# Grouped attention in a new group order, with earlier minima and unread products among the first scores

## Chip, cores and metric

The kernel runs on the eight cores of one Trainium2 chip. Each core gets all 1024 tokens, rolled so that its own block of 128 comes first, and the same weights, and writes the 128 rows of its block. The cores don't talk to each other. The time is the device time of the slowest core, in microseconds.

## The reference

A hybrid layer on x of 1 x 1024 x 512 in f32:

```python
x = x + attn_a(layernorm(x))     # convolution, blocks of 128 tokens, 16 heads, causal softmax
x = x + ffn(layernorm(x))        # top 16 of 64 experts of rank 16
x = x + attn_b(layernorm(x))     # the stage of this change
x = x + ffn(layernorm(x))
```

attn_b is grouped attention over all tokens: 32 query heads, 8 groups of 4 with one key and value head each, heads of 16:

```python
q = (x @ q_w.T + q_b)            # 32 heads of 16
k = (x @ k_w.T + k_b)            # 8 heads of 16, each repeated for 4 query heads
v = (x @ v_w.T + v_b)
attn = einsum('bhqd,bhkd->bhqk', q, k * scale)
m = max(attn, axis=-1); p = exp2(attn - m); p = p / sum(p)
out = einsum('bhqk,bhkd->bhqd', p, v) @ o_w.T + o_b
```

## The kernel before

The program goes through convolution and block attention, a first ffn, the grouped attention (`phase_gqa`) and a tail for the core's own block (`phase_own_tail`). Each phase writes the order of each engine's work out by hand, and semaphores join the engines. In the grouped attention a core has 128 queries of its own and 1024 keys.

The scores are computed twice. First as S, with queries in the output's partitions, to find each query's maximum: `score(m)` (TensorE, L1349) multiplies a query head j of group g by 512 of the keys (half h), 64 rows deep, and `maximum(m)` (VectorE, L1540) reduces it. `scores` lists these 64 products: first half 0 of groups 0 and 1 (8 products, `FIRST`), then their half 1 (8 products), then groups 2 to 7 with 8 each. S rotates over three banks (`RING`), so `score(m)` waits for `maximum(m - 3)`. When a group's eight are done, `both_halves` (two small VectorE operations, L1548 and L1549) takes the minimum of the negated maxima of the two halves, one maximum late, and `low_part` (L1553) its remainder, another maximum late. `turn_maxima` (TensorE, L1360) turns them into rows, and `max_row_out` (ScalarE, L1466, four small activations) writes these into spare rows of the query operand, so that the second product has the maximum already subtracted.

Second as E, with keys in the partitions: `key_scores(e)` (TensorE, L1369), a product of 128 keys with the four heads' queries of a group, 64 rows deep and 512 columns wide; 8 per group, 64 in all. ScalarE takes the exponential (L1509), again over three banks. After every four of them `mix` (L1381) multiplies the values by the exponentials, four products in four column strips, into `mix_ps`. After two mixes ScalarE copies the sum out (`mixed_out`, L1474), `turn_mix` (L1393) turns it back to queries in partitions, and VectorE adds up (`sums`, L1560), inverts and normalises (L1566, L1571) into the output tile. The turns of maxima and of the mix share one bank, `turn_ps`, so a turn of maxima waits for the sums of the mix before.

Even groups lie in rows 0 to 63 of the operands `q_op` and `k_op`, odd groups in rows 64 to 127 (`op_rows(g)`); groups 2p and 2p + 1 form pair p. The operands are made by selection products: `pick_queries` (L1328), `pick_keys(i)` (L1337), each copied out by ScalarE (`picked_out`, L1453 and L1458).

Order on TensorE: projections of keys and values (`project`, L26 to L28), with scores 0 to 5 among those of the second half, then scores 6 and 7, then a loop over steps t: `score(t + 8)` while there are any; a `pick_keys` in steps 0, 1, 3, 5, 6 (`PICK_AT`); `turn_values(1)` in step 1; `turn_maxima(n)` three scores after group n's last; from step 9 on (`LEAD`) `key_scores(t - 9)`, and in their turn `mix` and `turn_mix`. ScalarE and VectorE run through the same steps in order. Since a score product runs nine steps and eight products ahead of the key product, the two of one step belong to groups two apart, in one step of eight three apart.

`keep_running` (L31, its product at L36) multiplies the identity by itself into a bank that nobody reads; it stands before the stage and in the tail.

Of the kernel before, what the change touches and what calls it, by code (L numbers as in the profile page):

```python
# [5 lines left out]
F32 = mybir.dt.float32  # L6
F32R = mybir.dt.float32r
BF16 = mybir.dt.bfloat16
ALU = mybir.AluOpType
ACT = mybir.ActivationFunctionType  # L10
AX_X = mybir.AxisListType.X

P = 128
# [17 lines left out]
def keep_running(pe, core, bank, n):  # L31

    for _ in range(n):
        pe.matmul(bank[:, 0:P], core.ident[:, :], core.ident[:, :], start=True, stop=True, skip_group_check=True)  # L36


class Core:
# [23 lines left out]
    def sem(self, name):  # L63

        self.phase_sems.append(self.nc.alloc_semaphore(name=name))
        return self.phase_sems[-1]
# [1061 lines left out]
HEADS, GROUPS, DH = 32, 8, 16  # L1128
PER = HEADS // GROUPS
# [8 lines left out]
ROWS, MAX_ROW = 64, 32  # L1138
PRODUCTS = ((0, 0, 0), (1, 0, 1), (3, 1, 0))
EARLY = 2  # L1140
# [2 lines left out]
KEY_PICKS = ((0, 0), (0, 1), (1, 0), (1, 1), (0, 2), (1, 2), (0, 3), (1, 3))  # L1143


def op_rows(g):
    return slice(ROWS * (g % 2), ROWS * (g % 2) + ROWS)

# [8 lines left out]
def phase_gqa(core, scope, b, d, loaded, first_xT):  # L1157
# [8 lines left out]
    q_op = sb("q_op", [P, PER, PAIRS_G, P], F32R)  # L1166
    values = sb("v", [P, tiles, GROUPS, 32])
    neg_part = sb("neg_part", [P, GROUPS, PER, 2])
# [7 lines left out]
    own_head = sb("own_head", [P, PER])  # L1176
# [4 lines left out]
    S_ps, mix_ps = bank_a[0:3], bank_a[3]  # L1181
    E_ps, turn_ps = bank_b[0:3], bank_b[3]
# [18 lines left out]
    UNITS, QUAD, RING = tiles, 4, 3  # L1201

    LEAD, PICK_AT = 9, (0, 1, 3, 5, 6)
# [1 line left out]
    MIX_LAG, TURN_LAG, MAX_LAG = 2, 5, 3  # L1205
    EXPS = GROUPS * UNITS

    first_scores = [(g, j, 0) for g in range(EARLY) for j in range(PER)]
    FIRST = len(first_scores)
    scores = first_scores + [(g, j, h) for g in range(GROUPS) for j in range(PER) for h in range(2) if g >= EARLY or h]  # L1210
    ended = [max(m for m, (g, _, _) in enumerate(scores) if g == n) + 1 for n in range(GROUPS)]
    SCALE = 0.25 * LN2
    prob = sb("prob", [P, SLOTS, HALF])
    neg_max = sb("neg_max", [P, 2, PER])
    max_parts = sb("max_parts", [P, 2, 2, PER], F32R)
# [4 lines left out]
    min_ready, max_row_ready = sem("min_ready"), sem("max_row_ready")  # L1220
# [1 line left out]
    mix_turned, inv_ready, o_ready, sel_ready = sem("mix_turned"), sem("inv_ready"), sem("o_ready"), sem("sel_ready")  # L1222
    ob_loaded, x_biased = sem("ob_loaded"), sem("x_biased")

    max_rows = lambda n: slice(ROWS * (n % 2) + MAX_ROW, ROWS * (n % 2) + MAX_ROW + 2 * PER)
    max_step = lambda n: ended[n] + MAX_LAG
    max_exp = lambda n: max_step(n) - FIRST - LEAD
    mix_step = lambda n: FIRST + LEAD + UNITS * (n + 1) + MIX_LAG + TURN_LAG
# [9 lines left out]
    with nc.Block() as block:  # L1238
# [43 lines left out]
        def _(pe):  # L1282
# [9 lines left out]
            def project(u, between=((),) * 4, at_third=None):  # L1292

                w, h = units[u]
                if h:
                    pe.wait_ge(ln.lo_ready, 4)
                pe.wait_ge(w_lo_ready, w + 1)
                if u >= 2:

                    pe.wait_ge(*((lo_ready, 1) if w == K else (hi_ready, 2)))  # L1300
                for k in range(dk):
                    last = parts_matmul(pe, out_ps[u % 2][:, :], (w_hi[:, w, k, :], w_lo[:, w, k, :]),
                                        columns(k, h), start=(k == 0), stop=(k == dk - 1))
                    for m in between[k]:
                        score(m)
                    if k == 2 and at_third is not None:
                        at_third()
                last.then_inc(projected, 1)
# [30 lines left out]
                last.then_inc(picked, 1)  # L1339

            def score(m):
                g, j, h = scores[m]
                if m == 0:
                    pe.wait_ge(ln.lo_ready, 4)
                if j == 0:
                    pe.wait_ge(op_ready, 4 + KEY_PICKS.index((h, g // 2)) + 1)
                if m >= RING:
                    pe.wait_ge(part_ready, m - RING + 1)
                pe.matmul(S_ps[m % RING][:, :], q_op[op_rows(g), j, g // 2, :],  # L1349
                          k_op[op_rows(g), g // 2, tokens(h)], start=True, stop=True).then_inc(scored, 1)  # L1350

            def turn_maxima(n):
                if n == 0:
                    pe.wait_ge(v_ready, 2)
                pe.wait_ge(max_ready, n + 1)
                if n >= 1:
                    pe.wait_ge(max_row_ready, n)
                if mixes_before(n) > 0:
                    pe.wait_ge(sum_ready, mixes_before(n))
                pe.matmul(turn_ps[max_rows(n), 0:P], max_parts[:, n % 2, :, :].bitcast(F32).rearrange("p r j -> p (r j)"),  # L1360
                          core.ident[:, :], start=True, stop=True, skip_group_check=True).then_inc(max_turned, 1)

            def key_scores(e):
                g, u = e // UNITS, e % UNITS
                if u == 0:
                    pe.wait_ge(max_row_ready, g + 1)
                if e >= RING:
                    pe.wait_ge(exp_ready, e - RING + 1)
                pe.matmul(E_ps[e % RING][:, :].rearrange("p (j t) -> p j t", t=P),  # L1369
                          k_op[op_rows(g), g // 2, u * P:(u + 1) * P], q_op[op_rows(g), :, g // 2, :],  # L1370
                          start=True, stop=True).then_inc(keyed, 1)

            def mix(quad):
                n, second = quad // 2, quad % 2
                if quad == 0:
                    pe.wait_ge(v_ready, 2)
                pe.wait_ge(exp_ready, QUAD * (quad + 1))
                if n >= 1 and not second:
                    pe.wait_ge(mixT_ready, n)
                for i in range(QUAD):  # L1380
                    last = pe.matmul(mix_ps[32 * i:32 * i + 32, :], values[:, QUAD * second + i, n, :],  # L1381
                                     prob[:, (QUAD * quad + i) % SLOTS, :], start=not second, stop=bool(second),
                                     skip_group_check=True)
                last.then_inc(mixed, 1)
# [28 lines left out]
            score(3)  # L1413
            project(3, ((4,), (5,), (), ()), lambda: pick_keys(2))
            score(6)
            score(7)
            for t in range(EXPS + LEAD):
                m = t + FIRST
                if m < len(scores):
                    score(m)  # L1420
                if t in PICK_AT:
                    pick_keys(3 + PICK_AT.index(t))
                if t == 1:
                    turn_values(1)
                for n in range(GROUPS):
                    if m == max_step(n):
                        turn_maxima(n)
                e = t - LEAD
                if e == 0:
                    pe.wait_ge(op_ready, 12)  # L1430
                if e >= 0:
                    key_scores(e)
                    if mix_after(e) >= 0:
                        mix(mix_after(e))
                    if turn_after(e) >= 0:
                        turn_mix(turn_after(e))
# [5 lines left out]
        def _(act):  # L1442
# [18 lines left out]
            def max_row_out(n):  # L1461
                act.wait_ge(max_turned, n + 1)
                if n == 0:
                    act.wait_ge(sel_ready, 1)
                for j in range(PER):
                    last = act.activation(q_op[max_rows(n), j, n // 2, :], turn_ps[max_rows(n), 0:P], ACT.Copy,  # L1466
                                          scale=own_head[max_rows(n), j:j + 1])
                last.then_inc(max_row_ready, 1)

            def mixed_out(n):  # L1470
# [44 lines left out]
        def _(dve):  # L1515
# [19 lines left out]
                   .then_inc(lo_ready, 1)  # L1535

            def maximum(m):
                g, j, h = scores[m]
                dve.wait_ge(scored, m + 1)
                dve.tensor_reduce(neg_part[:, g, j, h:h + 1], S_ps[m % RING][:, :], AX_X, ALU.max, negate=True)\  # L1540
                   .then_inc(part_ready, 1)

            def both_halves(n):
# [23 lines left out]

            def normalise(n):
                dve.wait_ge(inv_ready, n + 1)
                out = b["o"][:, PER * DH * n:PER * DH * (n + 1)].rearrange("p (j e) -> p j e", e=DH)  # L1570
                dve.tensor_tensor(out, total[:, :, 0:DH], bcast(den_inv[:, n % 2, :], DH), ALU.mult).then_inc(o_ready, 1)  # L1571

            own = slice(OWN * P, (OWN + 1) * P)
# [9 lines left out]
            for t in range(EXPS + LEAD + 4):  # L1583
                m = t + FIRST
                if m < len(scores):
                    maximum(m)
                if t == 1:
                    unit(3)
                for step, lag in ((low_part, 1), (both_halves, 0)):
                    for n in range(GROUPS):  # L1590
                        if m == ended[n] + lag:
                            step(n)
                for lag, step in enumerate((sums, invert, normalise)):
                    e = t - LEAD - lag - 1
                    if 0 <= e < EXPS and turn_after(e) >= 0:
                        step(turn_after(e))
# [228 lines left out]
```

## Time and profile before

| | |
|---|---|
| time, median of 3 runs | 455.29 us (454.49 to 455.34) |
| time of the profiled execution | 454.82 us |
| its span on the slowest core (core 3) | 453.0 us |
| spans of the eight cores | 438.8 to 453.0 us |
| TensorE busy | 411.2 us (91%) |
| weight loads busy | 286.9 us (63%) |
| VectorE busy | 250.9 us (55%) |
| ScalarE busy | 201.1 us (44%) |
| GpSimd busy | 106.4 us (23%) |

The grouped attention's scores start at 333 us and its last turn of the mix is at 421.6 us of the slowest core's span; the tail ends at 453.0. The granted clock is TensorE's, as a share of 2.4 GHz: 1.00 is 2.4, 0.50 is 1.2 GHz. Start times in a timeline are more useful than durations, since TensorE works on several products at a time and the ends of matmuls are modelled.

### The profile page before, as it was taken

How to read it: one execution, taken by the hardware profiler on the slowest of the kernel's cores; microseconds unless marked ns; L12 is line 12 of the kernel's file. 1: busy time of each engine (PE TensorE's matmuls, PEld its weight loads, DVE VectorE, ACT ScalarE, POOL GpSimd, SP SyncE). 2: the span in 40 equal slices, each digit the busy share in tenths (PEclk: the TensorE clock that was granted, in tenths of full speed). 3: DMA queues.
4: the chain of work that ended last, by engine and by line, in shares of the span. 5: the costliest groups of instructions: out<-in, count | busy, mean ns of one | idle time of the engine just before them, and what ended most of it. 6: DMA issues, size and time to landing. Idle time of an engine off the chain costs nothing. (4 is left out here: it accounts for less than half of the span.)

```text
span 453.0 us, 6235 instructions; the slowest of 8 cores (438.8 to 453.0 us)
## 1 busy us (share of the span) xinstructions
PE 411.2 (91%) x2170; PEld 286.9 (63%) x2170; DVE 250.9 (55%) x738; ACT 201.1 (44%) x545; POOL 106.4 (23%) x104
## 2 busy tenths in 40 slices
PE   0899999989999986687899999999999999999896
PEld 0588777756777665565688788877854444443552
DVE  3837313976666566459842544554957634771240
ACT  1611001078888775634622122332445745788220
POOL 0836403633333232209552000000800000000000
PEclk9999999999999999798999999999999655999999
DMA  7950001900000000004000000000300000000000
GB/s 202 312 163 0 0 1 31 325 29 1 2 1 2 1 2 1 0 3 139 0 0 1 1 2 0 0 1 0 117 1 0 1 0 0 2 0 0 1 1 23
DMA packets 9342, 15.51 MB, mean 34 GB/s; under 512 B 1104, under 2 KB 4688, under 8 KB 9312
## 3 DMA queue, kind: packets, MB, share of 16 engines
q1 hardware_dynamic: 8992, 14.56, 10.4%
q10 hardware_dynamic: 320, 0.56, 0.5%
q8 instruction: 17, 0.28, 0.2%
q14 instruction: 13, 0.11, 0.1%
HBM read 14.86 MB, written 0.26 MB: 33 GB/s over the span
## 5 line engine op out<-in xcount | busy, mean ns | idle before, releaser
L615 ACT ACTIVATE a_prob<-a_prob,a_neg_max 128x128 f32<-128x128 f32 x128 | 49.9, 392 | 36.1 <-DVE a_neg_max L680 36.1
L1540 DVE TENSOR_REDUCE g_neg_part<-bank 128x1 f32<-128x512 f32 x64 | 42.4, 686 | 27.3 <-PE bank L1349 27.1
L504 POOL TENSOR_TENSOR a_prob<-a_prob,a_row_inv 128x512 f32<-128x512 f32 x32 | 33.3, 1040 | 70.2 <-DVE a_row_inv L687 70.2
L1509 ACT ACTIVATE g_prob<-g_b 128x512 f32<-128x512 f32 x64 | 36.1, 603 | 19.1 <-PE g_b L1369 18.7
L978 ACT COPY f_h_sb<-f_up 128x512 f32<-128x512 f32 x16 | 9.4, 588 | 53.6 <-PE f_up L28 53.6
L1369 PE MATMUL g_b<-g_q_op,g_k_op 64*128 64x512 f32 x64 | 31.5, 507 | 1.8 <-ACT g_prob L1509 1.2
L1349 PE MATMUL bank<-g_k_op,g_q_op 64*128 64x512 f32 x64 | 31.5, 513 | 0.0
L26 PE MATMUL c_conv<-c_ln_xT_hi,conv_lo 128*128 128x512 f32 x72 | 29.9, 416 | 0.9 <-DVE c_ln_xT_lo L210 0.9
L680 DVE CUSTOM_DVE_ANT_0 a_prob<-bank,a_mask 128x128 f32<-128x128 f32 x128 | 29.2, 285 | 2.3 <-PE bank L532 2.3
L27 PE MATMUL c_conv<-c_ln_xT_lo,conv_hi 128*128 128x512 f32 x72 | 29.3, 407 | 0.0
L28 PE MATMUL c_conv<-c_ln_xT_hi,conv_hi 128*128 128x512 f32 x72 | 29.3, 407 | 0.0
L542 PE MATMUL a_T<-ident,a_prob 128*128 128x128 f32 x128 | 20.7, 286 | 7.0 <-ACT a_probT L623 6.2
L26 PE MATMUL bank<-f_b_hi,f_hg_lo 128*128 128x512 f32 x64 | 25.5, 399 | 0.5 <-DVE f_hg_lo L912 0.3
L1349 PEld LDWEIGHTS bank<-g_k_op,g_q_op 64*128 64x128 f32 x64 | 13.6, 221 | 19.3 <-issue 13.6
L28 PE MATMUL bank<-f_b_hi,f_hg_hi 128*128 128x512 f32 x64 | 25.3, 396 | 0.0
L27 PE MATMUL bank<-f_b_lo,f_hg_hi 128*128 128x512 f32 x64 | 25.3, 395 | 0.0
L542 PEld LDWEIGHTS a_T<-ident,a_prob 128*128 128x128 f32 x128 | 15.0, 145 | 15.6 <-issue 12.5
L615 ACT ACTIVATION_READ_ACCUMULATOR a_prob<-a_prob,a_neg_max 128x1 f32 x128 | 24.2, 189 | 0.0
L907 DVE TENSOR_TENSOR f_hg<-f_spread_ps,f_h_sb 128x512 f32<-128x512 f32 x16 | 11.0, 690 | 23.6 <-issue 15.3
L1369 PEld LDWEIGHTS g_b<-g_q_op,g_k_op 64*128 64x128 f32 x64 | 14.0, 223 | 12.5 <-ACT g_prob L1509 8.8
L1381 PE MATMUL bank<-g_prob,g_v 128*32 128x512 f32 x128 | 21.4, 747 | 0.2
L912 DVE TENSOR_TENSOR f_hg_lo<-f_hg,f_hg_hi 128x512 fp32r<-128x512 f32 x16 | 11.4, 711 | 17.5 <-ACT f_hg_hi L986 17.5
(296 smaller groups left out, 942.7 us busy)
## 6 DMA issues: line engine op xcount, KB each, us to landing
raw<-in_conv_w SPq DMA_DIRECT2D x3, 768.0 KB, 13.1
raw<-in_AT SPq DMA_DIRECT2D x1, 2048.0 KB, 11.8
raw<-in_Bm SPq DMA_DIRECT2D x1, 2048.0 KB, 16.7
x<-in_x SPq DMA_DIRECT2D x6, 256.0 KB, 13.4
gqa_raw<-in_qwT SPq DMA_DIRECT2D x1, 1024.0 KB, 5.6
b_ow<-in_owT SPq DMA_DIRECT2D x1, 1024.0 KB, 5.9
x<-in_x ACTq DMA_DIRECT2D x2, 256.0 KB, 6.1
raw<-in_wq SPq DMA_DIRECT2D x1, 512.0 KB, 11.3
```

The source lines that it names most:

```text
L26: pe.matmul(out, stationary[1], moving[0], start=start, stop=False)
L27: pe.matmul(out, stationary[0], moving[1], start=False, stop=False)
L28: return pe.matmul(out, stationary[0], moving[0], start=False, stop=stop)
L504: pool.tensor_tensor(p, p, bcast(row_inv[:, n, :], P), ALU.mult).then_inc(prob_ready, 1)
L542: last = pe.transpose(T_ps[:, t], prob[:, n % RING, t], core.ident[:, :])
L615: last = act.activation(p, p, ACT.Exp, bias=neg_max[:, n, j:j + 1], scale=-1.0, accum_out=row_sum[:, n, j:j + 1])
L680: last = dve.tensor_tensor_reduce(out=prob[:, n % RING, t], in0=S_ps[n % BANKS][:, t], in1=mask[:, :], scale=-1.0, scalar=3e38, op0=ALU.ad ...
L1349: pe.matmul(S_ps[m % RING][:, :], q_op[op_rows(g), j, g // 2, :], k_op[op_rows(g), g // 2, tokens(h)], start=True, stop=True).then_inc(sco ...
L1369: pe.matmul(E_ps[e % RING][:, :].rearrange("p (j t) -> p j t", t=P), k_op[op_rows(g), g // 2, u * P:(u + 1) * P], q_op[op_rows(g), :, g // ...
L1381: last = pe.matmul(mix_ps[32 * i:32 * i + 32, :], values[:, QUAD * second + i, n, :], prob[:, (QUAD * quad + i) % SLOTS, :], start=not sec ...
L1509: act.activation(prob[:, e % SLOTS, :], E_ps[e % RING][:, :], ACT.Exp, scale=SCALE).then_inc(exp_ready, 1)
L1540: dve.tensor_reduce(neg_part[:, g, j, h:h + 1], S_ps[m % RING][:, :], AX_X, ALU.max, negate=True)\
```

## The change

It has three parts, all in `phase_gqa`. The groups are worked on in the order 0 2 1 3 4 6 5 7: what was group n becomes place n in the order, and operand rows, values and output columns are addressed with `ORDER[n]`. The minima of a group are taken right after its last maximum, and the low part one maximum later, each one maximum sooner than before. And `keep_running` is called among the first scores: two unread products between scores 6 and 7, then in steps 0 to 8 one where the step has a `pick_keys` and two where it has none: 15 in all, 13 of them in the loop.

```diff
+ORDER = (0, 2, 1, 3, 4, 6, 5, 7)
...
             def score(m):
-                g, j, h = scores[m]
+                n, j, h = scores[m]
+                g = ORDER[n]
...
-                pe.matmul(turn_ps[max_rows(n), 0:P], max_parts[:, n % 2, :, :].bitcast(F32).rearrange("p r j -> p (r j)"),
+                pe.matmul(turn_ps[max_rows(ORDER[n]), 0:P], max_parts[:, n % 2, :, :].bitcast(F32).rearrange("p r j -> p (r j)"),
...
             def key_scores(e):
-                g, u = e // UNITS, e % UNITS
+                n, u = e // UNITS, e % UNITS
+                g = ORDER[n]
                 if u == 0:
-                    pe.wait_ge(max_row_ready, g + 1)
+                    pe.wait_ge(max_row_ready, n + 1)
...
-                    last = pe.matmul(mix_ps[32 * i:32 * i + 32, :], values[:, QUAD * second + i, n, :],
+                    last = pe.matmul(mix_ps[32 * i:32 * i + 32, :], values[:, QUAD * second + i, ORDER[n], :],
...
             score(6)
+            keep_running(pe, core, E_ps[0], 2)
             score(7)
             for t in range(EXPS + LEAD):
                 m = t + FIRST
                 if m < len(scores):
                     score(m)
+                if t < LEAD:
+
+                    keep_running(pe, core, E_ps[0], 1 if t in PICK_AT else 2)
                 if t in PICK_AT:
                     pick_keys(3 + PICK_AT.index(t))
...
                 for j in range(PER):
-                    last = act.activation(q_op[max_rows(n), j, n // 2, :], turn_ps[max_rows(n), 0:P], ACT.Copy,
-                                          scale=own_head[max_rows(n), j:j + 1])
+                    last = act.activation(q_op[max_rows(g), j, g // 2, :], turn_ps[max_rows(g), 0:P], ACT.Copy,
+                                          scale=own_head[max_rows(g), j:j + 1])
...
-                out = b["o"][:, PER * DH * n:PER * DH * (n + 1)].rearrange("p (j e) -> p j e", e=DH)
+                g = ORDER[n]
+                out = b["o"][:, PER * DH * g:PER * DH * (g + 1)].rearrange("p (j e) -> p j e", e=DH)
...
-                for step, lag in ((low_part, 1), (both_halves, 0)):
+                for step, lag in ((low_part, 0), (both_halves, -1)):
```

## Rows read from the trace of the kernel before

**Rows 1.** Per core: span from first to last instruction, mean granted clock.

```profile
core 3: 453.0 us, clock 0.955
...
core 7: 438.8 us, clock 0.983
```

**Rows 2.** The page's clock line: 40 slices of 11.3 us, in tenths.

```profile
PEclk9999999999999999798999999999999655999999
```

**Rows 3.** Stretches, core 3: length, engines' busy us, clock, DMA share, GB/s.

```profile
350.00:355.00 5.00, 3.96 (x14) 1.91 (x14) 4.72 (x11) 4.92 (x12) 0.00 (x0) 0.88 0.00 0
...
380.00:385.00 5.00, 5.00 (x19) 1.98 (x18) 2.22 (x5) 2.20 (x4) 0.00 (x0) 0.55 0.00 0
```

**Rows 4.** The same view of core 7.

```profile
345.00:350.00 5.00, 4.35 (x15) 2.38 (x15) 4.09 (x10) 4.64 (x10) 0.00 (x0) 0.88 0.00 0
350.00:355.00 5.00, 5.00 (x17) 1.90 (x16) 2.59 (x4) 3.34 (x8) 0.00 (x0) 0.50 0.01 3
355.00:360.00 5.00, 4.68 (x23) 2.49 (x24) 3.26 (x8) 3.66 (x9) 0.00 (x0) 0.93 0.00 0
```

**Rows 5.** Timeline of TensorE: start, us, instruction [idle before]; first scores, unread products.

```profile
342.50 0.76 PE L1349 MATMUL bank<-g_k_op,g_q_op 64*128 64x512 f32 x3
343.19 0.50 PE L1337 MATMUL g_b<-g_kT_hi,g_pick 128*128 128x512 f32 x1
343.53 0.40 PE L1337 MATMUL g_b<-g_kT_lo,g_pick 128*128 128x512 f32 x1
343.86 0.49 PE L1349 MATMUL bank<-g_k_op,g_q_op 64*128 64x512 f32 x1
344.28 0.50 PE L1337 MATMUL bank<-g_kT_hi,g_pick 128*128 128x512 f32 x1
...
349.54 0.39 PE L1360 MATMUL g_b<-ident,g_max_parts 128*8 128x128 f32 x2
...
351.22 0.47 PE L1369 MATMUL g_b<-g_q_op,g_k_op 64*128 64x512 f32 x1 [0.64 <-ACT g_q_op L1466]
...
428.61 2.84 PE L36 MATMUL t_xT_ps<-ident 128*128 128x128 f32 x24
```

**Rows 6.** Timeline of TensorE, core 3, a group at half clock.

```profile
371.00 1.12 PE L1393 MATMUL g_b<-ident,g_mixT 128*128 128x128 f32 x4
...
378.17 0.62 PE L1369 MATMUL g_b<-g_q_op,g_k_op 64*128 64x512 f32 x1
378.60 0.62 PE L1349 MATMUL bank<-g_k_op,g_q_op 64*128 64x512 f32 x1
...
383.88 0.94 PE L1393 MATMUL g_b<-ident,g_mixT 128*128 128x128 f32 x4
```

**Rows 7.** Timeline of core 3, a group at full clock, with one maximum and one exponential.

```profile
391.31 0.50 PE L1349 MATMUL bank<-g_k_op,g_q_op 64*128 64x512 f32 x1
391.31 0.50 PE L1369 MATMUL g_b<-g_q_op,g_k_op 64*128 64x512 f32 x1
391.75 0.66 PE L1393 MATMUL g_b<-ident,g_mixT 128*128 128x128 f32 x4
...
394.12 0.38 PE L1360 MATMUL g_b<-ident,g_max_parts 128*8 128x128 f32 x2 [0.37 <-DVE g_total L1560]
...
395.85 0.50 PE L1349 MATMUL bank<-g_k_op,g_q_op 64*128 64x512 f32 x1
...
396.39 2.48 DVE L1540 TENSOR_REDUCE g_neg_part<-bank 128x1 f32<-128x512 f32 x4 [1.02 <-PE bank L1349]
...
396.62 0.60 ACT L1509 ACTIVATE g_prob<-g_b 128x512 f32<-128x512 f32 x1 [0.34 <-PE g_b L1369]
...
397.58 0.39 PE L1369 MATMUL g_b<-g_q_op,g_k_op 64*128 64x512 f32 x1
397.90 1.06 PE L1381 MATMUL bank<-g_prob,g_v 128*32 128x512 f32 x8
...
399.33 0.66 PE L1393 MATMUL g_b<-ident,g_mixT 128*128 128x128 f32 x4
```

More of the change, by code:

```diff
@@ L1206, in phase_gqa @@
     EXPS = GROUPS * UNITS
-    first_scores = [(g, j, 0) for g in range(EARLY) for j in range(PER)]
+    first_scores = [(n, j, 0) for n in range(EARLY) for j in range(PER)]
     FIRST = len(first_scores)
-    scores = first_scores + [(g, j, h) for g in range(GROUPS) for j in range(PER) for h in range(2) if g >= EARLY or h]
+    scores = first_scores + [(n, j, h) for n in range(GROUPS) for j in range(PER) for h in range(2) if n >= EARLY or h]
     ended = [max(m for m, (g, _, _) in enumerate(scores) if g == n) + 1 for n in range(GROUPS)]
@@ L1223, in phase_gqa @@
     ob_loaded, x_biased = sem("ob_loaded"), sem("x_biased")
-    max_rows = lambda n: slice(ROWS * (n % 2) + MAX_ROW, ROWS * (n % 2) + MAX_ROW + 2 * PER)
+    max_rows = lambda g: slice(ROWS * (g % 2) + MAX_ROW, ROWS * (g % 2) + MAX_ROW + 2 * PER)
     max_step = lambda n: ended[n] + MAX_LAG
@@ L1537, in maximum @@
             def maximum(m):
-                g, j, h = scores[m]
+                n, j, h = scores[m]
                 dve.wait_ge(scored, m + 1)
-                dve.tensor_reduce(neg_part[:, g, j, h:h + 1], S_ps[m % RING][:, :], AX_X, ALU.max, negate=True)\
+                dve.tensor_reduce(neg_part[:, n, j, h:h + 1], S_ps[m % RING][:, :], AX_X, ALU.max, negate=True)\
                    .then_inc(part_ready, 1)
@@ L1569, in normalise @@
                 dve.wait_ge(inv_ready, n + 1)
-                out = b["o"][:, PER * DH * n:PER * DH * (n + 1)].rearrange("p (j e) -> p j e", e=DH)
+                g = ORDER[n]
+                out = b["o"][:, PER * DH * g:PER * DH * (g + 1)].rearrange("p (j e) -> p j e", e=DH)
                 dve.tensor_tensor(out, total[:, :, 0:DH], bcast(den_inv[:, n % 2, :], DH), ALU.mult).then_inc(o_ready, 1)
```

## Prediction

> **What bounds the kernel now.** I read the per-core view first: core 3, which sets the time, spans 453.0 us at a mean granted clock of 0.955, core 7 438.8 at 0.983 [rows 1]. The core that kept the clock longer finished sooner. The page's clock line says where: apart from a dip earlier it reads 6, 5, 5 over slices 34 to 36 [rows 2], and these lie in the grouped attention, the stage that the change edits. The stretch view dates it: core 3 had the full clock until about 353.8 us (0.88 over 350 to 355) and half of it (0.50, 1.2 GHz) until about 384.5 (0.55 over 380 to 385) [rows 3], so for 30.7 us. On core 7 it was about 1.2 + 5 + 0.7 = 6.9 us [rows 4].
>
> What the clock costs is read from the group period, from one group's turn of the mix (L1393) to the next: 383.88 - 371.00 = 12.88 us at half clock [rows 6], 399.33 - 391.75 = 7.58 at full [rows 7]. Each microsecond at half clock loses 1 - 7.58/12.88 = 0.41 us. Core 3 loses 30.7 x 0.41 = 12.6 us, core 7 2.8.
>
> At half clock the two kinds of product follow each other at 0.43 us (378.17 to 378.60 [rows 6]) and TensorE bounds. At full clock TensorE is still first, but a group also needs eight maxima of VectorE at (2.48 - 0.69)/3 = 0.60 us, where 0.69 is a maximum alone [rows 7], and eight exponentials of ScalarE of up to 0.60: the other engines are near.
>
> **Part 1, the first scores.** The change puts products that nothing reads between scores. Twelve such products, 24 records, took 2.84 us in the tail [rows 5]: 0.237 each. Thirteen lie ahead of the first turn of maxima (L1360): 2 before the eighth score; 1, 1, 2, 1, 2, 1, 1 in steps 0 to 6; 2 in step 7. That is 3.1 us. They use all 128 rows, the scores 64. A 128-row product starts 0.42 us after a score (343.86 to 344.28), the next one 0.34 after it (343.19 to 343.53), and a score 0.33 after a 128-row product (343.53 to 343.86) [rows 5]. Where products follow one another in line the pace at full clock is 0.23 (395.85 to 397.58: eight products, seven steps of 0.25 [rows 7], the first 0.34). So into and out of the scores costs about 0.2 + 0.1 + 0.1 = 0.4. Where a selection product (L1337) follows the score, that is paid already; three places are new (after the seventh score, in steps 2 and 4): 1.2. One pairing is lost: three scores from 342.50 reach the next product in 0.69 [rows 5], which is 0.23 less than three in line would, since the eighth and ninth are on opposite rows; with order 0 2 they are on the same: 0.2. Sum 4.5 us.
>
> Is it covered? From 342.50 to 351.22 TensorE waits 0.64 us, ahead of the first key product, behind ScalarE's maximum rows [rows 5]. That chain starts at the turn of maxima (349.54) and moves with it, so the gap covers only what stands behind the turn: one score, two unread products and the next score (about 1.6 us) fit into the 1.68 from 349.54 to 351.22. I charge all 4.5. Bounds: 3.1, if the three new switches cost nothing; 4.5 + 13 x 0.23 = 7.5, if the clock is down there.
>
> **Part 2, opposite rows.** Score and key products of one step belong to groups two places apart. Before, 0 and 2, 1 and 3 lie on the same 64 rows; in the new order they lie on opposite rows in seven steps of eight. The trace has such pairs already: at 391.31 a score and a key product start together and the next work starts 0.44 later [rows 7], as after a single one. So a pair should cost one product. The Trainium skill, page "TensorE: Matmul & The Clock Gate", section "Part 3: Packing small matmuls — row/col tiling", says that a weight load overlaps running products only when the row groups differ; by it, same-row products would pay their load too, and pairing would bring more than I reckon. The trace disagrees: eight same-row products keep a pace of 0.25 us.
>
> At full clock a group gains less than seven times 0.23 = 1.6 us, since two of its pieces end on other engines. (a) From the turn of the mix (391.75) to the turn of maxima (394.12) [rows 7] pass 2.37 us: turn, one score, its maximum, the sums, all in line. Pairing shortens none of it; the earlier minima take one small operation out, 0.07. (b) Four scores and four keys stand between the mixes: 395.85 to 397.58, and the mix at 397.90 [rows 7]. The first score's maximum starts at 396.39, ends at 397.08 and frees the bank for the fourth score (ring of three). The first key's exponential starts at 396.62 now, 0.43 after its product; with the product moved up to 395.85 it ends at about 397.0, and the fourth key product waits for that. So the fourth pair comes at 397.1, not 397.58: 0.48. (c) VectorE now reads its last maximum at once, so that the minima wait for it, some 0.1 us, with the next maxima queued behind; its 1.02 us of idle time there [rows 7] hides it, and without that cover it costs 0.1. Gain 0.55, 7.58 to 7.03. At half clock four pairs save 4 x 0.43 = 1.7 and the piece to the turn of maxima 0.4: 12.88 to 10.8.
>
> Scores run beside keys for six groups. In the first two, from the first key product to the first turn of the mix, ScalarE sets the pace for some 4 us (table load, maximum rows); I put their gain at 0.7. Then come four groups at 0.55: 2.2. At full clock the change comes to 4.5 - 2.9 = +1.6 us. The new order of groups in values and outputs costs nothing: the same instructions with other addresses.
>
> **Part 3, the clock.** It fell on core 3 at 353.8, after the first scores with their switches, the 0.64 us gap and 64-row products; in the groups from 391.31 to 399.33 it held. The unread products fill the stretch up to the first key product. Behind it they stop, and there pairs only bunch the same work: ScalarE sets the pace until the first mix, so TensorE will be idler there than now. I therefore expect the fall again on most cores, a few us later. But at half clock a group then takes 10.8 us instead of 12.9 for the same work, and the clock came back on core 3 in the densest of it (after a mix, a pair and the turn at 383.88 [rows 6]). I take 10 us at half clock on the slowest core, between core 7's 6.9 and half of core 3's 30.7, at 1 - 7.03/10.8 = 0.35: 3.5 us stay of the 12.6.
>
> **The sum.** Against the profiled execution (454.82 us: 453.0 of span and 1.8 around it): +1.6 - 12.6 + 3.5 = -7.5, so 447.3. The median of the three timed runs stands 0.5 above it: 447.8.
>
> **The rivals.** A, the clock holds through the stage: 454.82 + 1.6 - 12.6 = 443.8, 444.3 on the median. For it: the unread products stand where the clock was lost. Against: they stop where ScalarE's chain begins. B, the fall lasts as long as now. Then 30.7 us hold 2.4 groups at -2.1, three more go at -0.55, the front adds 4.5: -2.2, 453.1 on the median. For it: the 30.7 us on core 3 were dense work for TensorE too, and the clock stayed down. C, slower: with pairs TensorE idles more often, the clock falls and stays down to the last scores. From the first key product to the turn of the mix at 399.33 core 3 took 48.1 us; at half clock it would take (19.8 - 2.1) + 3 x 10.8 = 50.1, one more group 3.2 above its 7.58, plus 4.5 in front: +9.7, 465. The change turns slower than before when the stretch at half clock passes (12.6 - 1.6)/0.35 = 31 us on the slowest core. Against: sparse work is only some 4 us, and the pairs make the rest denser. D, products on opposite rows don't overlap in a stream, since each pair needs two loads, and the pair seen stood alone behind a mix. Then the change is its front cost at the clock of now: 454.8 + 4.5 + 0.5 = 460; with the clock back, about 450.
>
> **How the numbers follow.** The forecast (a short stretch at half clock, 445 to 451) gets 0.50; A 0.13; B 0.17, with 0.03 of it within 0.2% of now; C 0.10; D 0.06, half of it slower; 0.04 for what I don't see, half slower. The range takes in A and most of B: 443.5 to 454. A measurement of this kernel tells 0.2% (0.9 us) from no change. Faster 0.80, within 0.2% 0.05, slower 0.15.
>
> **What would show it.** The first turn of maxima comes about 4.5 us later after the seventh score, with no long wait before the first key product. Score and key products start at the same time in seven of eight steps. The group period is 7.0 at full clock, 10.8 at half. The slowest core's mean clock rises to about 0.975. I am wrong if the products of a step start 0.23 apart, if the period falls to 6.5 (then the other engines leave more than I read), or if the clock line still reads 5 over three slices.

## The result, and the profile after

The changed kernel takes 451.16 us (median of four runs) against 455.31 before; the ratio of the executions without a disturbed die is 0.9886 with a 95% interval of 0.9849 to 0.9924. The forecast was 447.8 with a range of 443.5 to 454: the sign and the range held, the gain was 4.2 us and not 7.5. The profiled execution took 452.02 us, its slowest core 450.2. One of the four executions (482.73 us) and many of those of the experiments below had a die at a lower clock through all stages, so the experiments are compared by the slowest core of a die whose four mean clocks are above 0.94 ("undisturbed die"), and by landmarks in the trace.

The page's span and clock lines, and three rows of the per-core view, answer to [rows 1, 2]:

```profile
span 450.2 us, 6295 instructions; the slowest of 8 cores (441.2 to 450.2 us)
...
PEclk9999999899999998798899999999999968999999
```

```profile
core 2: 450.2 us, clock 0.963
core 3: 446.1 us, clock 0.979
...
core 7: 446.6 us, clock 0.975
```

The low slices of the stage shrank from 655 to 68. The stretch view of core 2, the slowest (length, busy us of each engine, clock, DMA share, GB/s), beside [rows 3]:

```profile
355.00:360.00 5.00, 4.83 (x25) 2.52 (x24) 3.61 (x9) 3.65 (x8) 0.00 (x0) 1.00 0.01 3
360.00:365.00 5.00, 3.58 (x17) 1.21 (x19) 3.20 (x7) 4.28 (x11) 0.00 (x0) 0.89 0.00 0
365.00:370.00 5.00, 5.00 (x18) 1.38 (x16) 2.56 (x5) 3.29 (x8) 0.00 (x0) 0.50 0.00 0
370.00:375.00 5.00, 5.00 (x23) 1.72 (x20) 2.95 (x7) 2.55 (x5) 0.00 (x0) 0.58 0.00 0
```

From 363.9 to 374.2 the clock is at half: 1.1 + 5 + 4.2 = 10.3 us, where core 3 before had 30.7. It fell after the stretch with most idle time (TensorE busy 3.58 of 5 us) and came back after two mixes with pairs between them.

The first scores and the first key products, timeline of TensorE on core 2 (start, us, instruction [idle before]), beside [rows 5]:

```profile
345.16 0.50 PE L1356 MATMUL bank<-g_k_op,g_q_op 64*128 64x512 f32 x1
345.59 0.71 PE L36 MATMUL g_b<-ident 128*128 128x128 f32 x4
346.23 0.73 PE L1356 MATMUL bank<-g_k_op,g_q_op 64*128 64x512 f32 x2
346.89 0.49 PE L36 MATMUL g_b<-ident 128*128 128x128 f32 x2
347.14 0.48 PE L1343 MATMUL g_b<-g_kT_hi,g_pick 128*128 128x512 f32 x1
...
356.66 0.39 PE L1367 MATMUL g_b<-ident,g_max_parts 128*8 128x128 f32 x2
...
358.35 0.47 PE L1377 MATMUL g_b<-g_q_op,g_k_op 64*128 64x512 f32 x1
...
360.17 0.49 PE L1377 MATMUL g_b<-g_q_op,g_k_op 64*128 64x512 f32 x1 [0.33 <-ACT g_prob L1522]
...
360.65 0.50 PE L1377 MATMUL g_b<-g_q_op,g_k_op 64*128 64x512 f32 x1
...
362.42 0.49 PE L1377 MATMUL g_b<-g_q_op,g_k_op 64*128 64x512 f32 x1 [1.26 <-ACT g_prob L1522]
```

From the seventh score to the first turn of maxima it is 356.66 - 345.16 = 11.50 us, before 7.04: 4.46 more. From there to the first key product 1.69, before 1.68. Behind it TensorE waits 0.33 and 1.26 us for ScalarE.

A whole group at full clock, same view, beside [rows 7]:

```profile
378.93 0.50 PE L1356 MATMUL bank<-g_k_op,g_q_op 64*128 64x512 f32 x1
378.93 0.50 PE L1377 MATMUL g_b<-g_q_op,g_k_op 64*128 64x512 f32 x1
379.26 0.39 PE L1356 MATMUL bank<-g_k_op,g_q_op 64*128 64x512 f32 x1
379.27 0.40 PE L1377 MATMUL g_b<-g_q_op,g_k_op 64*128 64x512 f32 x1
379.50 0.39 PE L1356 MATMUL bank<-g_k_op,g_q_op 64*128 64x512 f32 x1
379.50 0.41 PE L1377 MATMUL g_b<-g_q_op,g_k_op 64*128 64x512 f32 x1
380.21 0.49 PE L1356 MATMUL bank<-g_k_op,g_q_op 64*128 64x512 f32 x1 [0.29 <-DVE g_neg_part L1553]
380.21 0.50 PE L1377 MATMUL g_b<-g_q_op,g_k_op 64*128 64x512 f32 x1
380.71 1.06 PE L1389 MATMUL bank<-g_prob,g_v 128*32 128x512 f32 x8
...
382.14 0.66 PE L1401 MATMUL g_b<-ident,g_mixT 128*128 128x128 f32 x4
...
384.45 0.38 PE L1367 MATMUL g_b<-ident,g_max_parts 128*8 128x128 f32 x2 [0.77 <-DVE g_total L1573]
...
388.97 0.50 PE L1356 MATMUL bank<-g_k_op,g_q_op 64*128 64x512 f32 x1
389.31 0.39 PE L1377 MATMUL g_b<-g_q_op,g_k_op 64*128 64x512 f32 x1
389.63 0.66 PE L1401 MATMUL g_b<-ident,g_mixT 128*128 128x128 f32 x4
```

Pairs start within 0.01 us of each other and follow at 0.23 to 0.34. The fourth waits for VectorE (380.21 is 1.28 after the first; before the last key product came 1.73 after the first score). The turn of maxima comes 2.31 us after the turn of the mix, 0.77 of it waiting for the sums. The four group periods are 7.24, 7.49, 7.25 and 7.25. The one of 7.49 has two products in line at 388.97 and 389.31: in that step the places are three apart (3 and 6, groups 3 and 5), and both groups lie on rows 64 to 127. The same happens at places 1 and 4 (groups 2 and 4), just ahead of the first turn of the mix (374.24 and 374.58).

The same four landmarks account for the slowest cores:

| us | before, core 3 | after, core 2 | difference |
|---|---|---|---|
| seventh score starts | 342.50 | 345.16 | +2.66 |
| to the first key product | 8.72 | 13.19 | +4.47 |
| to the last turn of the mix | 70.40 | 60.49 | -9.91 |
| to the end | 31.38 | 31.36 | 0 |
| span | 453.0 | 450.2 | -2.8 |

The first line is no effect of the change: from the first score to the seventh it is 9.53 us before and 9.54 after, so the difference arose ahead of the scores. The seventh score starts between 338.6 and 342.5 us on the cores of before, between 339.9 and 345.2 after. Core 7 after lost no clock in the stage and still spans 446.6 us, because it came to it at 345.22. In a second profile of the changed kernel cores 2 and 7 start it at 342.10 and 342.49.

### The profile page after: what moved, and what is told of

Its sections match the earlier page's. It is cut to its first block and busy times, and to the rows that moved or that the text cites. A ratio compares the mean times of both kernels' runs of the same rounds, so it can differ in the third digit from the quotient of the medians.

```text
span 450.2 us, 6295 instructions; the slowest of 8 cores (441.2 to 450.2 us)
## 1 busy us (share of the span) xinstructions
PE 406.6 (90%) x2200; PEld 284.5 (63%) x2200; DVE 251.3 (56%) x738; ACT 200.8 (45%) x545; POOL 106.5 (24%) x104
## 5 line engine op out<-in xcount | busy, mean ns | idle before, releaser
L1377 PE MATMUL g_b<-g_q_op,g_k_op 64*128 64x512 f32 x64 | 27.4, 489 | 2.1 <-ACT g_prob L1522 2.1
L1356 PE MATMUL bank<-g_k_op,g_q_op 64*128 64x512 f32 x64 | 27.6, 493 | 1.2 <-DVE g_neg_part L1553 1.2
L1356 PEld LDWEIGHTS bank<-g_k_op,g_q_op 64*128 64x128 f32 x64 | 11.7, 199 | 20.0 <-issue 10.4
L553 PE MATMUL a_O<-a_probT,a_v 128*64 128x128 f32 x256 | 18.4, 288 | 3.3 <-DVE a_oT_lo L691 3.3
L1262 POOL TENSOR_TENSOR g_w_lo<-gqa_raw,g_w_hi 128x512 fp32r<-128x512 f32 x2 | 2.5, 1280 | 73.9 <-ACT g_w_hi L1491 73.9
## 6 DMA issues: line engine op xcount, KB each, us to landing
x<-in_x SPq DMA_DIRECT2D x6, 256.0 KB, 12.1
```

The costliest lines, as they stand in the source:

```text
L553: last = pe.matmul(O_ps[64 * head:64 * head + 64, t], V[:, 4 * half_of(w) + j, e:e + 64], probT[:, (2 * w + head) % RING, t], start=True, ...
```

## The experiments

Two theories stood against each other. P: the pairs shorten the stretch at half clock, and the unread products are a cost in front. U: the unread products save the clock. "Way" below is the time from the first key product to the last turn of the mix; it holds all of the stage's clock loss.

**One part at a time.**

Unread products alone, the other two parts as before:

```diff
             score(6)
+            keep_running(pe, core, E_ps[0], 2)
             score(7)
...
+                if t < LEAD:
+                    keep_running(pe, core, E_ps[0], 1 if t in PICK_AT else 2)
```

> The kernel before plus the 15 unread products; old group order, old minima. Theory P (the pairs shorten the stretch at half clock, the unread products are a cost of 4.2 us that only delays the fall): TensorE spends 13 x 0.237 + 3 x 0.4 = 4.3 us more ahead of the first turn of maxima, the clock falls later on fewer cores, but where it falls it stays down as long as now, so 455 to 459 us. Rival U (the unread products save the clock): the stretch at half clock is gone on the slowest core too, 12.6 - 4.3 = 8 us faster, 447 us.

The order alone:

```diff
-                if t < LEAD:
-                    keep_running(pe, core, E_ps[0], 1 if t in PICK_AT else 2)
...
-                for step, lag in ((low_part, 0), (both_halves, -1)):
+                for step, lag in ((low_part, 1), (both_halves, 0)):
```

(against the changed kernel, and without the two ahead of `score(7)`)

> The kernel before with the new group order alone. Theory P: no cost in front; the clock falls where it fell before on all cores, soon after the first key product, and comes back within about 10 us; groups 7.3 us at full clock: 446 to 448 us, faster than the whole change. Rival U: the clock stays down as long as before, 455.3 - 2 to 3 = 452 to 453 us, slower than the whole change.

The earlier minima alone:

```diff
-                for step, lag in ((low_part, 1), (both_halves, 0)):
+                for step, lag in ((low_part, 0), (both_halves, -1)):
```

> The kernel before with the earlier minima alone. Both theories: 0.07 us per group taken from the way to the turn of maxima, at most 0.5 us in all; 454.8 to 455.3 us, no difference that can be told.

Order and minima, no unread products:

```diff
-            keep_running(pe, core, E_ps[0], 2)
             score(7)
...
-                if t < LEAD:
-                    keep_running(pe, core, E_ps[0], 1 if t in PICK_AT else 2)
```

> The changed kernel without its unread products. Theory P: 4.5 us of front cost gone, the clock falls on all cores but comes back within about 10 us: 445.5 to 448 us. Rival U: without the unread products the clock stays down as before, about 452 us, no better than the change.

And the changed kernel beside the next group, on the same chip:

> The changed kernel again, beside the next three on one chip. Runs so far: per undisturbed die, the slowest of four cores spans 443.2 us with the order alone and 442.0 with order and minima. Theory P (the unread products are a cost of 4.5 us once the pairs are there): 446.5 us for the slowest core of such a die, 450 for the time. Rival U (they pay for themselves through the clock): 442 or less.

Measured; slowest core of an undisturbed die as mean and its standard error over so many dies:

| kernel | slowest core, us | dies | way at full clock | cores whose clock fell | for how long, us |
|---|---|---|---|---|---|
| before, beside the first four | 451.0 ± 0.5 | 11 | | 8 of 8 (first profile) | 6.8 to 30.7 |
| unread products alone | 446.9 ± 0.7 | 8 | 58.3 | 1 of 4 | 13.7 |
| order alone | 443.2 ± 0.3 | 8 | 57.4 | 6 of 8 | 3.4 to 13.7 |
| earlier minima alone | 450.3 ± 1.1 | 7 | none | 4 of 4 | 10.2 to 34.1 |
| order and minima | 442.0 ± 0.4 | 8 | 56.8 | 3 of 4 | 3.4 to 10.2 |
| changed | 444.7 ± 0.4 | 8 | 56.8 | 6 of 16 (two profiles) | 3.4 to 10.2 |

Falls are counted in profiled executions, on undisturbed dies. A fall need not cost time: with the order alone cores 1 and 4, and with order and minima core 3, had half the clock for 3.4 us right behind the first key product and no longer way than the cores that kept it: TensorE waits for ScalarE there (0.75 us ahead of a key product at 354.59 on core 1). Core 1 with the order alone, way 57.47 us, in the stretch view:

```profile
350.00:355.00 5.00, 3.73 (x14) 1.61 (x14) 4.37 (x10) 4.92 (x12) 0.00 (x0) 0.66 0.00 0
```

Neither theory stands whole. The unread products do hold the clock when they are alone (1 core of 4 fell, and spans fell by 4.1 us though TensorE has 4.2 us more in front), which P denied: the expected 455 to 459 did not come. With the pairs it looks the same, on few cores: 6 of 16 fell with the unread products, 9 of 12 without. But the order alone gains 7.8 us, and with it in place taking the unread products out gains another 2.7 ± 0.6 (444.7 to 442.0, two groups of runs whose kernels of before agree within 0.2). So U falls too: both parts save the same loss, and only one of them charges for it. They do it in different ways. That the order keeps cores up isn't shown (6 of 8 fell, 8 of 8 before), but the clock comes back sooner: no core with pairs was down for longer than 14 us, where six of the eight cores before had 20.5 us and the slowest 30.7, and the earlier minima alone gave 10 to 34 us (ways up to 71.1). The earlier minima alone can't be told from the kernel before, as expected. The saving of 2.7 is less than the 4.3 us of front that goes; more falls without the unread products would fit that, but so few cores don't show it.

What a fall costs hangs on where it lies. Two cores in the stretch view, first core 2 with the unread products alone:

```profile
350.00:355.00 5.00, 4.01 (x18) 2.42 (x17) 4.66 (x10) 4.92 (x13) 0.00 (x0) 1.00 0.01 3
355.00:360.00 5.00, 4.98 (x19) 2.48 (x20) 2.75 (x8) 3.47 (x7) 0.00 (x0) 0.67 0.00 0
360.00:365.00 5.00, 5.00 (x17) 2.08 (x17) 1.67 (x4) 2.62 (x8) 0.00 (x0) 0.50 0.00 0
365.00:370.00 5.00, 5.00 (x18) 2.05 (x17) 2.35 (x4) 2.59 (x5) 0.00 (x0) 0.50 0.00 0
370.00:375.00 5.00, 4.63 (x24) 2.27 (x23) 3.35 (x11) 3.22 (x9) 0.00 (x0) 0.97 0.00 0
```

then core 3 with the order alone:

```profile
350.00:355.00 5.00, 3.40 (x16) 1.34 (x14) 4.53 (x11) 4.92 (x12) 0.00 (x0) 0.62 0.00 0
355.00:360.00 5.00, 5.00 (x18) 1.82 (x18) 1.93 (x6) 2.98 (x7) 0.00 (x0) 0.50 0.00 0
360.00:365.00 5.00, 4.98 (x18) 1.41 (x17) 2.20 (x6) 2.79 (x8) 0.00 (x0) 0.52 0.01 3
```

3.3 + 10 + 0.3 = 13.6 us on same rows, 3.8 + 5 + 4.8 = 13.6 by these stretches on opposite rows; their ways are 63.88 and 60.58 us, 5.6 and 3.1 over those at full clock. This is mostly the place and not the pairs: the second fall begins 0.3 us behind its first key product, the first one 5.7 us behind, where the mixes have begun. Two falls at one place, from 5.0 to 8.4 us behind the first key product, cost 1.14 us on same rows (unread products alone, core 4 of the other die) and 1.15 on opposite ones (order alone, core 5). From 5.6 us behind the first key product on, a microsecond at half clock costs 5.6/13.6 = 0.41 on same rows and, on core 2 of the changed kernel, 3.7/10.2 = 0.36 with pairs, as forecast (0.41 and 0.35).

At full clock the landmarks price the parts. From the first key product to the first turn of the mix: 13.26 us with old order and old minima, 13.25 with the order alone, 12.86 with order and minima. From there to the last turn: 45.02, 44.20, 43.90. So the order is worth 0.8 us, the earlier minima 0.7 (0.4 of it at the first turn of the mix, which I had expected at nothing). In front the order costs 7.24 - 7.01 = 0.23, the lost pairing.

**Where the unread products belong.** Five instead of fifteen, where TensorE waits anyway:

```diff
                 if e >= 0:
+                    keep_running(pe, core, mix_ps, {3: 1, 5: 4}.get(e, 0))
                     key_scores(e)
```

> Order and minima as changed; no unread products among the first scores, but one ahead of the fourth and four ahead of the sixth key product (five instead of fifteen), where TensorE waits 0.33 and 1.26 us for the exponentials in the changed kernel. Theory P, with the fall caused by the idle stretch right behind the first key product: no cost, and fewer cores fall; slowest core of an undisturbed die 440 to 441 us against 442.0 without. If the fall is decided ahead of the first key product, 442 to 443, no better.

440.5 ± 0.4 us (8 dies) against 442.0 ± 0.4 without; 1 core of 4 fell, against 3 of 4. From the first key product to the first turn of the mix it is 12.86 us, as without them: they cost nothing. The gain of 1.5 us says that work behind the first key product still bears on the loss; four cores each are too few to count falls by.

The same five in the old order:

> The old group order with the earlier minima, and the five unread products ahead of the fourth and sixth key product. In the earlier minima alone (same rows, no unread products) all four cores of the undisturbed die fell, for 13 to 34 us, and the way from the first key product to the last turn of the mix was 60.8 to 71.1 us. If five unread products in the right place do for the clock what the pairs do, few cores fall and the way is 57.6 to 60 us. If the pairs are needed, most cores fall, and those that fall stay down for 15 us or more: 62 us and longer.

7 cores of 8 fell (counted on both dies), with ways of 62.7 to 82.9 us; the core that held had 58.3. Three undisturbed dies gave 454.0 ± 0.9, slower than the kernel before beside them (450.2 ± 0.8), and the limit of 0.94 left out the die with the longest fall. The worst, core 2, in the stretch view:

```profile
345.00:350.00 5.00, 4.36 (x17) 1.95 (x16) 4.75 (x12) 4.17 (x8) 0.00 (x0) 1.00 0.00 0
350.00:355.00 5.00, 5.00 (x17) 3.50 (x18) 2.55 (x4) 3.39 (x9) 0.00 (x0) 0.65 0.01 3
...
405.00:410.00 5.00, 5.00 (x18) 1.92 (x18) 2.38 (x6) 2.12 (x4) 0.00 (x0) 0.54 0.01 3
```

It stays at half from 351.5 to the last scores, TensorE recorded busy for all of it: rival C of the prediction, in the old order. Without pairs the five products come too late for most cores, and at half clock they lengthen the way (first key product to first turn 23.3 to 23.9 us on five cores, 20 in the kernel before). With pairs nothing of that length appeared in any of the kernels: 13.7 us is the longest.

**The wait for the sums.** VectorE takes the sums ahead of the maximum of the step:

```diff
                 m = t + FIRST
+                e = t - LEAD - 1
+                if 0 <= e < EXPS and turn_after(e) >= 0:
+                    sums(turn_after(e))
                 if m < len(scores):
                     maximum(m)
...
-                for lag, step in enumerate((sums, invert, normalise)):
+                for lag, step in ((1, invert), (2, normalise)):
```

> Order and minima as changed, no unread products, and VectorE takes the sums of a turned mix ahead of the maximum of the same step. If the turn of maxima is late because the sums stand behind a maximum (0.76 us of TensorE wait per group in the changed kernel), the way from the turn of the mix to the turn of maxima falls from 2.31 to about 1.5 us and the group period from 7.25 to about 6.6: five groups, 3 us faster than order and minima alone, 439. If another engine is next at once (ScalarE's maximum rows), the period stays above 7.0 and the gain under 1 us.

Core 0, timeline of TensorE:

```profile
366.25 0.66 PE L1401 MATMUL g_b<-ident,g_mixT 128*128 128x128 f32 x4
...
367.41 0.39 PE L1356 MATMUL bank<-g_k_op,g_q_op 64*128 64x512 f32 x1
367.72 0.38 PE L1367 MATMUL g_b<-ident,g_max_parts 128*8 128x128 f32 x2
...
372.80 0.66 PE L1401 MATMUL g_b<-ident,g_mixT 128*128 128x128 f32 x4
```

(This kernel too has no unread products.) The turn of maxima follows the last score at once, 1.47 us after the turn of the mix; the period is 6.55; slowest core 439.2 ± 0.5 (10 dies) against 442.0 ± 0.4 of order and minima, though all four cores of the profiled undisturbed die fell. The wait was an order of work, not a limit of VectorE.

The same edit in the old order (with the earlier minima):

> The old group order with earlier minima and the sums ahead of the maximum. If the turn of maxima waits for the sums whatever the rows, the way from the turn of the mix to the turn of maxima falls from 2.31 to 1.5 us here too. TensorE's same-row products are then next: five of them (1.4 us) lie between the two turns, so it should end at about 2.0 instead of 1.48, and the group period at full clock at 7.2 us against 6.55 with pairs: with this, pairing is worth 0.65 us a group, more than twice the 0.25 it is worth without.

Turn to turn of maxima 1.93 us, period 7.14: TensorE's own products are next, as expected. So with this wait gone a group gains 7.14 - 6.55 = 0.59 from opposite rows, against 7.51 - 7.25 = 0.26 with it (the earlier minima in both; the periods are those of kernels with and without the order). Three dies gave 447.9 ± 2.3, too few for a time.

**Together.** Sums first and five unread products:

> The two together. If they are independent (one saves clock at the start, one the group period), their gains add: 437 to 438 us for the slowest core of an undisturbed die. If shorter groups leave TensorE too idle to hold the clock, the period gain is given back and it is above 440.

438.2 ± 0.6 (8 dies), 2 cores of 4 fell; way 53.9 at full clock. The gains nearly add. With one more ahead of the first key product:

```diff
+                    keep_running(pe, core, mix_ps, {0: 1, 3: 1, 5: 4}.get(e, 0))
```

> New order, minima, sums first, and six unread products: one ahead of the first key product as well, where TensorE waits some 0.6 us for ScalarE. If the fall is decided by the sparse stretch around the first key products, fewer cores fall than the 2 of 4 with five unread products; slowest core of an undisturbed die 436 to 437.5 us, way from the first key product to the last turn 53.9 us on nearly every core. The way from the turn of maxima to the first key product stays at 1.68 us or grows by 0.1. If it makes no difference to the falls, 438.2 as with five.

437.0 ± 0.4 (5 dies, kernel before beside it 450.2 ± 0.8), and the way is 54.0 us on all eight cores: none fell. Core 1, timeline of TensorE:

```profile
348.03 0.49 PE L36 MATMUL bank<-ident 128*128 128x128 f32 x2
348.64 0.50 PE L1377 MATMUL g_b<-g_q_op,g_k_op 64*128 64x512 f32 x1
...
350.05 0.49 PE L36 MATMUL bank<-ident 128*128 128x128 f32 x2
...
351.47 1.16 PE L36 MATMUL bank<-ident 128*128 128x128 f32 x8
352.80 0.49 PE L1377 MATMUL g_b<-g_q_op,g_k_op 64*128 64x512 f32 x1 [0.17 <-ACT g_prob L1519]
```

The six fit into the three waits; the last wait is 0.17 where it was 1.26. From the turn of maxima to the first key product it is 1.59 us, not 1.68, and from there to the first turn of the mix 12.96, not 12.87: together nothing. The one undisturbed execution took 439.24 us, beside 450.5 to 455.4 of the kernel before.

Only the one ahead of the first key product, to see which wait decides:

> The last kernel with a single unread product, the one ahead of the first key product; none ahead of the fourth and sixth. With six, no core of eight fell (54.0 us from the first key product to the last turn of the mix on all eight); with the five later ones alone two of four fell; with none four of four. If the wait ahead of the first key product decides the fall, this one product keeps all cores up: 54.0 on nearly every core. If it takes the whole sparse stretch, about half of the cores fall, for 7 to 10 us: 57 us on those.

3 cores of 8 fell, each with a way of 57.4 us; 442.16 us against 453.81, ratio 0.9737 (0.9718 to 0.9756). Core 5, the slowest, in the stretch view:

```profile
350.00:355.00 5.00, 4.44 (x20) 1.84 (x19) 4.82 (x11) 4.67 (x10) 0.00 (x0) 1.00 0.00 0
355.00:360.00 5.00, 3.74 (x17) 1.31 (x17) 1.82 (x5) 3.18 (x8) 0.00 (x0) 0.60 0.01 3
```

Again it falls in the sparse stretch, 3.9 us behind the first key product. The wait ahead of the first key product alone doesn't decide it. That both placements together keep every core up rests on one profiled execution of eight cores; the timed executions point the same way, with mean clocks below 0.98 on none of the 20 cores of undisturbed dies with six products, on 4 of 32 with the five later ones and on 11 of 32 with the single one (three different chips).

## Why the prediction was right or wrong

*The bound.* Right: the stage loses most to the clock, and the change acts there. The loss of core 3 was 70.40 - 58.28 = 12.1 us (58.28 is the way of the old order and minima at full clock, on the cores that kept it with the unread products alone), I had 12.6. One price for every microsecond at half clock was too simple: core 7 lost 60.13 - 58.28 = 1.9 us and not 2.8, since its fall lay close behind the first key product.

*The front cost.* Right: 4.5 forecast, 4.46 measured, with the lost pairing of 0.2 in it (0.23 measured) and nothing covered.

*Opposite rows.* The mechanism is right: pairs in a stream start together, so rival D falls. The term was mis-sized: -2.9 us at full clock was forecast, -1.5 measured (58.28 to 56.8), and only 0.8 of it is the order's. Three steps failed. The 0.7 us for the first two groups from pairing were 0.0; the 0.4 gained there comes from the minima. In step (b) I put the mix 0.32 us behind the fourth pair, as behind a product in a stream, but the pair now follows a wait, and the mix came 0.50 behind it (380.21 to 380.71): 0.18 per group. And I counted only the seven steps that become pairs, not the eighth, which had been a pair and is one no longer when the places are 1 and 4 or 3 and 6: 0.23 in such a group. The period became 7.25 and 7.49, not 7.03. Step (a) was right to 0.01: 2.31 us, set by the sums. That the sums themselves stand behind a maximum I read in the rows and took for a limit; one moved call takes out 0.84 (2.31 to 1.47).

*The clock.* The size for the slowest core was right by the rows: 10.3 us at half clock and 3.7 us lost, for 10 and 3.5. The price of 0.35 a microsecond was worked out and held; the 10 us were a choice between two rows, and that they came so close is luck. That pairs shorten the fall was right and is shown by the order alone; that they do so because the work is denser stays argued. What I had wrong is how many cores fall: I expected "the fall again on most cores, a few us later", and gave the unread products no credit because they stop at the first key products. 6 of 16 fell, later indeed (4.7 to 6.2 us behind the first key product, before 0.6 to 2.6), where 6 of 8 fell with the order alone. What decides between two cores that run the same program was not found; in every trace here the fall began between the first key product and 6.2 us behind it. The slowest core's mean clock rose to 0.963 and not to 0.975: of the 0.037 that it lacks to the full clock the stage makes 0.011, the rest was lost elsewhere.

*The sum.* On the slowest cores, from the seventh score to the last turn, 5.4 us were gained, 7.5 forecast. The 2.1 between are 1.4 of the opposite rows and minima, 0.5 of the loss before and 0.2 of the loss after. The other part of the miss isn't in the stage: core 2 reached it 2.7 us later than core 3 had. I had carried the slowest core's arrival over from one execution, as if the same core at the same delay would set the time again. On the chip where both ran on undisturbed dies, the slowest core of a die went from 451.2 ± 0.7 to 444.7 ± 0.4, which is 6.5 ± 0.8.

*The rivals.* A (no fall) holds on 10 of 16 cores but not on a whole chip, since the slowest of eight counts. B did not come: no core with pairs was down for 30 us. C was seen only in the old order. The half-clock period of 10.8 us can't be judged: no core ran a whole group at half clock; pairs in a stream follow at 0.43 there (365.28 to 365.71), as assumed.

## What to carry to other kernels

Two edits that protect the same thing don't add: measure each alone and the two together, and keep the one that is free. Here the pairs make a loss of clock short and the unread products make it rarer; those cost 4.3 us in front where they stand, but nothing in the waits of the engine. Ask of a stretch at half clock where it lies before you price it: where the engine waits for another one anyway, it costs nothing. Where an engine waits for another, ask what stands ahead of the awaited instruction in that engine's own order before calling it the bound. A core's time in a stage is read between landmarks, since its arrival there differs by several us between cores and executions (core 2 of the changed kernel: 345.16 and 342.10).

## What the runs showed of the hardware

Two products of 64 rows and 512 columns on opposite rows start within 0.01 us of each other in a stream of pairs, at full clock every 0.23 us (379.27 to 379.50), at half every 0.43. A product of 64 rows among products of 128 costs about 0.4 us of switching [rows 5]. That a change of tiling mode drains TensorE is what the Trainium skill, page "TensorEngine Tiling (Array Packing)", section "Key Properties", says; the 0.4 us fit it. The rule of the Trainium skill, page "TensorE: Matmul & The Clock Gate", section "Part 3: Packing small matmuls — row/col tiling", that weight loads overlap running products only when the row groups differ, weighed in the prediction, fell again: the same-row products at 388.97 and 389.31 are 0.34 us apart right behind a mix, as the pairs there are, and the load for the second starts at 389.08, beside the first.

The clock fell to 1.2 GHz on all eight cores of the kernel before with no idle gap of TensorE longer than 0.65 us in the 15 us ahead of the fall, and in the worst case stayed there for 58 us (351.5 to about 410) with TensorE recorded busy throughout; of cores that ran the same program in the same execution some fell and some did not. Falls with pairs cost nothing to 4.3 us of the way, falls on the same rows 1.1 to 24.6.
